# First attention of an audio tower: where the first two banks of score products stand in TensorE's step

### Which function is being tuned?

```python
scores = jnp.einsum('bhqd,bhkd->bhqk', q, k) / jnp.sqrt(jnp.float32(dk))
mask = jnp.tril(jnp.ones((s, s), bool))
p_ = jax.nn.softmax(jnp.where(mask, scores, -1e+32), axis=-1) * mask
distcum = jnp.cumsum(p_, axis=-1)
disttotal = p_.sum(-1, keepdims=True)
dist = jax.lax.stop_gradient(jnp.sqrt(jnp.clip((disttotal - distcum) * pos, 0.0)))
gamma = -jax.nn.softplus(gammas)[None]
total_effect = jnp.clip(jnp.exp(dist * gamma), 1e-05, 100000.0)
scores = jnp.where(mask, scores * total_effect, -1e+32)
p = jax.nn.softmax(scores, axis=-1)
p = p.at[:, :, 0, :].set(0.0)
out = jnp.einsum('bhqk,bhkd->bhqd', p, v)
return out.transpose(0, 2, 1, 3).reshape(b, s, d) @ out_w.T + out_b
```

### Which lines change?

The first two groups of score products (range(0, 2)) leave the head of TensorE's step b, where they belonged to batch b + 1, and are issued at the end of step b for batch b + 2, between the projection and the last third of the transposes. The other three groups stay. Nothing is added or removed, and the other engines' orders are the same.

```diff
                     def step(b, u, there):
-                        if there(1):
-                            scores(b + 1, 1 - u, range(0, 2))
                         if there(-2):
                             weighted_values(b - 2, u)
                         if there(1):
                             scores(b + 1, 1 - u, range(2, NB))
                         if there(-1):
                             transposes(b - 1, 1 - u, (0, 1))
                         if there(-2):
                             projection(b - 2, u)
+                        if there(2):
+                            scores(b + 2, u, range(0, 2))
                         if there(-1):
                             transposes(b - 1, 1 - u, (2,))
```

### What does the profiler show before the change?

One profiled execution on the slowest core, in us unless ns is written; L12 is line 12 of the kernel. 1 busy time (PEld: TensorE's weight loads), 2 busy tenths in 40 slices (PEclk: granted clock), 3 DMA queues, 4 the chain that ended last, 5 costly groups with the idle time before them and its releaser, 6 DMA issues. The chain is left out here.

```text
span 1099.5 us, 19359 instructions
## 1 busy us (share of the span) xinstructions
PE 833.6 (76%) x5743; PEld 675.2 (61%) x5743; DVE 861.6 (78%) x2897; ACT 579.6 (53%) x1260; POOL 110.0 (10%) x86
## 2 busy tenths in 40 slices
PE   5877942778887787777539899988577777589897
PEld 2666632667776776667316777778355555366775
DVE  5777747899999999996457888887398888577774
ACT  1233336998999999987113333333143333255653
POOL 1111000000000000000001112111053334000000
PEclk9788876787887778777759999999698889588988
DMA  1003000000000000000000000000000000000000
GB/s 44 25 19 124 41 8 3 4 6 3 2 2 4 3 2 2 2 1 1 1 0 1 1 0 0 0 0 1 0 1 0 0 0 2 1 1 0 0 0 40
DMA packets 20331, 9.52 MB, mean 9 GB/s; under 512 B 17728, under 2 KB 19776, under 8 KB 19904
## 3 DMA queue, kind: packets, MB, share of 16 engines
q1 hardware_dynamic: 20288, 8.99, 3.1%
HBM read 6.89 MB, written 1.05 MB: 7 GB/s over the span
## 5 line engine op out<-in xcount | busy, mean ns | idle before, releaser
L656 PE MATMUL psum<-QK,Qd 128*128 (+12 forms) x512 | 100.4, 353 | 44.9 <-DVE top L805 35.1
L668 PE MATMUL psum<-W,S 128*128 128x128 f32 x384 | 83.1, 388 | 61.0 <-DVE S L842 31.4
L656 PEld LDWEIGHTS psum<-QK,Qd 128*128 128x128 f32 x512 | 92.5, 230 | 57.3 <-DVE top L805 41.5
L668 PEld LDWEIGHTS psum<-W,S 128*128 128x128 f32 x384 | 66.3, 201 | 70.5 <-issue 32.1
L218 PE MATMUL psum<-fill_x,fill_w 128*128 128x512 bf16 x225 | 87.8, 467 | 17.7 <-PEq L177 8.9
L683 PE MATMUL psum<-PT,Vm 128*128 128x128 f32 (+1 forms) x512 | 91.4, 339 | 3.5 <-issue 3.5
L1131 POOL TENSOR_TENSOR Wn<-Wn,winv 128x1024 f32<-128x1024 f32 x16 | 32.0, 2000 | 603.8 <-DVE winv L1169 603.8
L805 DVE CUSTOM_DVE_ANT_0 S<-psum,causal 128x256 f32<-128x256 f32 (+15 forms) x256 | 61.7, 296 | 33.1 <-PE psum L656 25.8
L683 PEld LDWEIGHTS psum<-PT,Vm 128*128 128x128 f32 x512 | 79.4, 199 | 10.9 <-issue 4.4
L731 ACT ACTIVATE Ex<-Ex,scale 128x256 f32<-128x256 f32 (+15 forms) x256 | 78.3, 395 | 10.9 <-DVE Ex L821 10.7
L814 DVE TENSOR_TENSOR_SCAN Ex<-tables_sb,Ex 128x2176 f32<-128x2176 f32 x16 | 74.8, 4675 | 6.9 <-ACT Ex L721 6.9
(11 more groups left out here) (303 smaller groups left out, 1922.5 us busy)
## 6 DMA issues: line engine op xcount, KB each, us to landing
tables_sb<-tables SPq DMA_DIRECT2D x1, 2176.0 KB, 8.2
chunks<-x_chunks SPq DMA_DIRECT2D x16, 128.5 KB, 2.1
Qd<-QK SPq DMA_DIRECT2D x128, 8.0 KB
W<-weights SPq DMA_DIRECT2D x1, 1842.0 KB, 12.2
out<-h_all SPq DMA_DIRECT2D x1, 1024.0 KB, 3.8
W<-weights SPq DMA_DIRECT2D x1, 655.5 KB, 4.0
```

The lines of the kernel that those rows point to most:

```text
L656: last = t_.matmul(psum[:, (u * NB + n) % 2, at:at + SPAN[j]], Qd[:, u, j].rearrange("p h q -> p (h q)"), QK[:, bass.ds(b * ROWS, SPAN[j]) ...
L668: last = t_.transpose(psum[:, 2 + 2 * ((3 * u + c) % 2) + n // 4, (n % 4) * P:(n % 4 + 1) * P], S2[:, at:at + P], ident)
```

### How long did it take before?

| | before |
|---|---|
| time, median of 3 | 1104.76 us (1101.4 to 1104.92) |
| time of the profiled execution | 1101.46 us |
| its span | 1099.5 us |
| granted TensorE clock, mean | 0.831 |
| PE, PEld busy | 833.6 us (76%), 675.2 us (61%) |
| DVE busy | 861.6 us (78%) |
| ACT busy | 579.6 us (53%) |

### Did it help?

The kernel now needs 2.0% more time.

The changed kernel takes 1125.35 us (median of 4 runs, 1123.0 to 1125.64); the kernel before took 1103.08 us (median of 4 runs, 1091.25 to 1104.92). The ratio is 1.0198, 95% interval 1.0163 to 1.0233: slower by about 2%, clear of the noise, with the medians 22.3 us apart. Against the 19 runs of the kernel before that were taken with the experiments (median 1104.82 us) it is 20.5 us. The forecast was 1132 us with a range of 1116 to 1141. The profiled execution of the changed kernel has a span of 1123.2 us at a mean granted clock of 0.826 (before: 1099.5 us at 0.831).

What follows compares the result with a forecast made beforehand. The prediction took a ring of ScalarE and TensorE work to bound the first attention's step; 13 x 2.17 = 28 us, taken as 27 us for the clock, gave 1104.8 + 27 = 1132 us, range 1116 to 1141.

Steps and rivals of the forecast that it cites:

- The ring and not VectorE: First attention: ScalarE and TensorE set the 21.98 us step; if VectorE did, about 1101 us (faster 0.04, same 0.05).
- The delay per step: Last third of the transposes: 3.00 us of scores less 0.48 us, less 0.35 us of ScalarE's wait, leaves 2.17 us.
- The number of steps: First attention: the scores stand in front of a last third in steps 1 to 13, 13 x 2.17 = 28 us.
- A higher clock: Moved scores: at the higher clock now and then, so 27 us; all at double speed (1.5 us), 9 us left.

### Why was the prediction right on the direction and too high on the size?

**The main cause.** The change puts two groups of score products in front of the last third of the transposes instead of behind it, and in this stage the step is set by a ring: ScalarE's shifted exponentials release the second third, TensorE runs it, the projection and the last third, ScalarE copies the last third, then runs roots, exponentials and the next shifted exponentials. ScalarE's wait for the last third grew from 1.15 us to 3.54 us in a settled step, and the period from 22.04 us (mean of 21.97 and 22.11) to 23.89 us. Over 13 periods that made 20.97 us of the 23.7 us between the two spans; the measured difference of the medians is 22.3 us. With the two groups put back behind the last third, which is TensorE's old order, the kernel took 1104.68 us against 1104.82 us, so the whole loss goes with the exchange of these two neighbours. The low clock is the other half of the cause: the scores take 4.17 us there at a granted clock of 0.50, and with TensorE given 16 more transposes ahead of the second third, so that the clock is back before the scores, they take 2.19 us and the changed kernel took 1100.41 us. With the scores in their old place and 16 more transposes in the last third, the same 3.54 us of waiting came up and the kernel took 1132.16 us.

**The ring and not VectorE: right.** The prediction took the last third to be on the path that sets the step, and VectorE to get slack. VectorE's wait for scores did rise, from 11.9 us to 29.4 us, but ScalarE, which closes the ring, waits for nothing but the last third in the settled steps: its wait for VectorE's row minima, 0.36 or 0.48 us a step before, is gone. The Trainium skill, in Perfetto Trace Analysis, Optimization Strategy, says to look in the regime of interest for the gaps on the engine one optimises and for what blocks it. Here ScalarE's longest regular gap, 1.15 us, named the chain, while TensorE's busy share, 78% of this stage, would not have shown it.

**The delay per step: the mis-sized term.** The prediction took the scores at 3.00 us, their time in one step of the kernel before, and the delay at 2.17 us a step. In that step the last part of the scores ran at the higher clock already (0.95 from 318.5 us, 0.50 before that), and over the steps they took between 2.56 and 4.07 us. In the new place they take 4.17 us, 1.17 us more, at a granted clock of 0.50, and the third behind them takes 1.07 us instead of 1.97 us, 0.90 us less, as the clock is back by then. That the third would run at another clock was in no term. Two neighbours overlap by 0.2 us in the records, so the third starts 3.76 us behind the end of the projection (417.28 to 421.04 us) where it had started 0.48 us behind it: 3.28 us later, against the 2.52 us of the prediction. Less the 0.90 us that is 2.38 us, and so much longer is the time from the end of the projection to ScalarE's copy: 4.87 us (417.28 to 422.15 us) against 2.49 us (314.63 to 317.12 us). Less 0.42 us of waits for VectorE and about 0.1 us by which the exponentials shorten (5.03 to 4.89 us), that is about 1.85 us a step. So two errors of the clock, 1.17 us too little for the scores and 0.90 us too much for the third, cancelled in large part, and that was luck.

**The number of steps: too even.** 13 x 1.85 us would be 24 us, and it was 20.97 us. The first of the 13 periods grew by 0.43 us only (21.70 to 22.13 us): it has no projection, the scores took 3.17 us there, and TensorE's idle time that they fill was 1.46 us instead of 0.48 us. The last grew by 0.92 us (22.98 to 23.90 us), as ScalarE had already lost 1.49 us there waiting for VectorE to mask the scores. The prediction counted every step alike.

**A higher clock: right that it would cut the loss, wrong on how far.** The prediction reckoned that with all scores at double speed, 1.5 us, 9 us would be left. At full clock they take 2.19 us, as the 3.00 us that it halved were at full clock in part. That was measured with the first third of the transposes run three times: the scores stand in the same new place, the changed kernel needs 1100.41 us, and nothing of the loss is left (ratio to the kernel before 0.9955). The last third speeds up as well (1.04 us for 1.97 us), and in most steps so does the second, which the 9 us left out. The same repeats in the kernel before bring 1107.87 us, not a gain but a loss of 0.35%. So the edit is worth 25 us only where the slow scores stand on the ring: the loss is the position and the low clock together. With the clock back in time the new position even came out 0.8% ahead of the old one with the same repeats (ratios 0.9955 and 1.0035, each to its own runs of the kernel before, the intervals apart).

**The clock on the ring.** In the changed kernel the clock falls once a step, while TensorE runs the first third of the transposes, after 2.2 to 2.5 us of idle time. In a settled step it is at 0.50 from about 410.9 us, before the 3.53 us idle time ahead of the second third, through the second third and the projection until the scores are done at about 421.0 us. The Trainium skill, in TensorE: Matmul & The Clock Gate, HAM oscillation — how this bites in real kernels, describes loops in which a wait for DMA between bursts sends the engine back to its lower clock and every turn pays anew. The trace agrees in that the clock falls anew each step, here with waits for VectorE and ScalarE, and that the 12 scores take 4.17 us against 2.19 us at full clock. The 16 repeats did not prevent the fall. They gave TensorE work in the low stretch, and the clock came back during them (at 421.0 us in a step whose scores start at 423.36 us). The change also lengthens the wait ahead of the second third (it was about 0.8 to 1.5 us in the settled steps), because the second third now comes later relative to the first: 4.64 us (409.92 to 414.56 us) against 2.74 us.

**What stays open.** About 3 us of the 23.7 us between the spans lie behind the first attention, in code that is the same, and no run looked for a cause. The trace of the kernel before is of one of its faster runs (1101.46 us), and its other runs spread over 6 us (1100.78 to 1106.91 us, with one at 1091.25 us), so they may be no more than that spread. Why the repeats of the first third cost 3 us in the kernel before was read from its waits and not tested by a further run. Nor did any run issue the scores earlier without putting them in front of the last third.

### What carries over to other kernels?

Where two engines release each other in a ring, the price of moving work is the time that it stands in the ring less the idle time it fills there, and it comes back every step; with one group in front of the third instead of two the cost was nothing, as idle time, a third at the higher clock in every other step and ScalarE's short waits for VectorE took it up. Price work on TensorE at the clock of the place it moves to, not of the place it leaves (3.00 us against 4.17 us), and price what stands behind it again. Repeated work in an idle stretch, during which the clock comes back, can be worth more than the order of the work, 25 us here, but only where the slow stretch lies on the path: in the other order the same repeats cost 3 us. Where the clock stands has to be read in short stretches, as the idle time that one sees first need not be the one before the fall.

### What did the runs show of the hardware that was not expected?

- The changed kernel settled into a step in which the clock comes back at the same place each time: eleven of its waits for the third lie between 3.30 and 3.54 us, and the score stretch is 4.17 us in each of the last six steps that have it. The kernel before alternates, with score stretches from 2.56 to 4.07 us.
- With half the scores in front, steps of 21.64 and 22.74 us alternate strictly, the last third taking 1.07 us in one and 1.84 us in the next.
- The clock does not fall in TensorE's longest idle time of the changed kernel's step, the 3.53 us ahead of the second third: it is at 0.50 already when that starts, after 2.17 us of idle time and most of the first third.
- Adding 16 transposes a step took the changed kernel from 1.0198 to 0.9955 of the time of the kernel before, and the kernel before to 1.0035 of its own.
